# A gated linear attention kernel: first gate's sums by scans on VectorE, three products on both row halves of the array

## What was changed

The product with `cum_half` goes. The first gate's pre-activation is produced with the features on the partitions (four bf16 products of 128 columns in place of one of 512), and two scans of 256 elements on VectorE take the sums, one backwards, one forwards; a factor of 0 at each chunk's first element resets them. ScalarE's exponentials read the sums from SBUF, with the factor 1/16 in their scale. The weights `WG`, `WQKB` and `WKB` hold their second 256 columns in rows 64 to 127, and the products with them become products of 64 rows, alternating between the two halves of the array; their other operand is copied to the other 64 partitions by three new transfers a tile. The product of the outputs stays in its turn but the addition and store of a tile's result come one turn later (`LAG` 5), the products with `WQ` and `WK` and the first scores come one turn earlier, and most other operations have another place in their engine's list.

```diff
-LAG = 4
-FILL = 5
+LAG = 5
+FILL = 6
-        WQKB = sb("WQKB", [P, HD])
-        WG = sb("WG", [P, HD])
-        WKB = sb("WKB", [P, HD])
+        WQKB = sb("WQKB", [P, HD // 2])
+        WG = sb("WG", [P, HD // 2])
+        WKB = sb("WKB", [P, HD // 2])
+        HIDG = sb("HIDG", [P, P])
+        HIDK = sb("HIDK", [P, P])
+        GSUM = sb("GSUM", [P, HD + 1])
+        RESET = sb("RESET", [P, HD // 2])
...
+        by_half = C0.rearrange("p (h n t) -> p n h t", h=2, n=NP)
+        gate_sums = GSUM[:, 1:HD + 1].rearrange("p (h n t) -> p h n t", h=2, n=NP)
+        MID, MIDS, MIDD = D2[:, 0:D], F[:, 0:2, 0:D], F[:, 2:4, 0:D]
...
+            pool.memset(GSUM[:, :], 0.0)
+            pool.memset(RESET[:, :], 1.0).then_inc(s_ones, 1)
+            pool.memset(RESET[:, 0:HD // 2:DK], 0.0)
...
+        def z_features():
+            r = slice(0, len(Z_SLABS) * GR)
+            for p in range(NP):
+                last = pe.matmul(by_half[:, p], ZW[r, 0, cols(p)], ZS[r, 0, :], start=True, stop=True)
+            return last
+        def half_pairs(out, w, *srcs):
+            for p in range(NP // 2):
+                for n, src in enumerate(srcs):
+                    r = slice(DK * n, DK * n + DK)
+                    last = pe.matmul(out[:, n, cols(p)], w[r, cols(p)], src[r, :], start=True, stop=True)
+            return last
+        def half_rows(out, x0, x1, w):
+            for n, src in enumerate((x0, x1)):
+                r = slice(DK * n, DK * n + DK)
+                last = pe.matmul(out[:, n, :], src[r, :], w[r, :], start=True, stop=True)
+            return last
...
         def pe_tiles
-            pairs(D0, lambda k, p: LS3[d % 2][:, 0, cols(p)], lambda k: cum_half).then_inc(s_d_g1_ps, 1)
-            pairs(D2, lambda k, p: WQKB[:, cols(p)], lambda k: HQ[d % 2][:, :]).then_inc(s_d_q2_ps, 1)
+            half_pairs(MIDD, WQKB, HQ[d % 2], HQ[d % 2]).then_inc(s_d_q2_ps, 1)
-            pairs(C0, lambda k, p: WG[:, cols(p)], lambda k: HID2[:, :]).then_inc(s_c_zg_ps, 1)
+            half_pairs(MIDS, WG, HID2, HIDG).then_inc(s_c_zg_ps, 1)
-            z_product(0).then_inc(s_c_z0_ps, 1)
+            z_features().then_inc(s_c_z0_ps, 1)
-            pe.matmul(C0, HID1[:, :], WKB[:, :], start=True, stop=True).then_inc(s_c_k2_ps, 1)
+            half_rows(MIDS, HIDK, HID1, WKB).then_inc(s_c_k2_ps, 1)
...
         def dve_tiles
+            dve.tensor_tensor(OUT[:, :], MID, X1B[e % 2][:, :], ALU.add).then_inc(s_e_out, 1)
...
+            dve.wait_ge(s_c_ls, c + 1)
+            dve.tensor_tensor_scan(GSUM[:, 0:HD // 2][:, ::-1], RESET[:, :], LS3[c % 2][:, 0, 0:HD // 2][:, ::-1], 0.0, ALU.mult, ALU.add).then_inc(s_d_scan0, 1)
...
+            dve.wait_ge(s_d_scan0, c + 1)
+            dve.tensor_tensor_scan(GSUM[:, HD // 2 + 1:HD + 1], RESET[:, :], LS3[c % 2][:, 0, HD // 2:HD], 0.0, ALU.mult, ALU.subtract).then_inc(s_d_scan1, 1)
...
         def act_tiles
-            act.wait_ge(s_d_g1_ps, d + 1)
-            act.activation(EP[:, :], D0, ACT.Exp).then_inc(s_d_exp1, 1)
-            act.activation(EN1[:, :], D0, ACT.Exp, scale=-1.0).then_inc(s_d_exp1, 1)
+            act.wait_ge(s_d_scan1, d + 1)
+            act.activation(halves(EN1), gate_sums, ACT.Exp, scale=-1.0 / NORMALIZER).then_inc(s_d_exp1, 1)
+            act.activation(halves(EP), gate_sums, ACT.Exp, scale=1.0 / NORMALIZER).then_inc(s_d_exp1_y, 1)
...
         def sp_tiles
+            sp.dma_start(HIDG[DK:P, :], HID2[0:DK, :]).then_inc(s_c_hidg, 16)
+            sp.dma_start(HIDK[0:DK, :], HID1[DK:P, :]).then_inc(s_c_hidk, 16)
+            sp.dma_start(HQ[c % 2][DK:P, :], HQ[c % 2][0:DK, :]).then_inc(s_c_hqd, 16)
```

More of the change, by code:

```diff
@@ L286, in program @@
         s_c_hidden = sem("c_hidden")
+        s_c_hidg = sem("c_hidg")
+        s_c_hidk = sem("c_hidk")
         s_c_logit_ps = sem("c_logit_ps")
+        s_c_v_ps = sem("c_v_ps")
         s_c_zparts = sem("c_zparts")
@@ L344, in program @@
         s_d_norm = sem("d_norm")
+        s_e_rms = sem("e_rms")
         s_d_stated = sem("d_stated")
[L346 to L349, removed]
+        s_e_rmsog = sem("e_rmsog")
+        s_e_y_ps = sem("e_y_ps")
+        s_e_out = sem("e_out")
+        s_e_store = sem("e_store")
         LOW = 2 ** DIGIT - 1
@@ L402, in program @@
         s_zeros = sem("zeros")
+        s_ones = sem("ones")
         s_frame = sem("frame")
@@ L461, in pool_pads @@
             pool.memset(CREST[:, :, :, :], 0.0)
+            pool.memset(GSUM[:, :], 0.0)
+            pool.memset(RESET[:, :], 1.0).then_inc(s_ones, 1)
+            pool.wait_ge(s_ones, 1)
+            pool.memset(RESET[:, 0:HD // 2:DK], 0.0)
             pool.memset(COUNTI[:, :], 0)
             pool.memset(WEIGHT[:, PICKS - 1:PICKS], 0.0)
[L464 to L467, removed]
+            pool.memset(EXPS[:, :, NKV:NPAD, :], 0.0).then_inc(s_pads, 1)
         def pool_ones():
@@ L751, in z_product, with halves @@
             return pe.matmul(C0, ZS[r, g, :], ZW[r, g, :], start=True, stop=True)
+        def z_features():
[3 more added lines that the diff above has]
+            return last
+        def halves(a):
+            return a[:, :].rearrange("p (n h t) -> p h n t", n=NP, h=2)
         def v_product(xmt):
@@ L826, in state_outputs, with ffn_out, pe_first_tiles @@
             return last
-        def ffn_out():
+        def ffn_out(out, og):
             for p in range(NP):
-                last = pe.matmul(D1[:, D:2 * D], OG[:, p, :], WO[:, p, :], start=p == 0, stop=p == NP - 1)
+                last = pe.matmul(out, og[:, p, :], WO[:, p, :], start=p == 0, stop=p == NP - 1)
             return last
-        def pe_first_tiles(l, a, b, c, d):
+        def pe_first_tiles(l, a, b, c, d, e):
+            if c == 0:
+                pe_v_rest()
+            if d >= 0:
+                pe.wait_ge(s_c_sigm, d + 1)
+                pe.wait_ge(s_d_q1, d + 1)
+                gate_products(LS3[d % 2], CUME[d % 2]).then_inc(s_d_g2_ps, 1)
@@ L972, in pe_first_tiles @@
             if b >= 0:
+                pe.wait_ge(s_b_ot, 4 * b + 4)
+                transposes(TA, flat(OT[:, :, :]), GROUPS).then_inc(s_b_ot_ps, 1)
+            if c >= 0:
+                pe.wait_ge(s_c_hidk, 16 * c + 16)
+                pe.wait_ge(s_c_by_label, c + 1)
+                half_rows(MIDS, HIDK, HID1, WKB).then_inc(s_c_k2_ps, 1)
+                if c == 0:
+                    pe.wait_ge(s_vall, 2)
+                    pe.wait_ge(s_w3, 80)
+                if c >= 1:
+                    pe.wait_ge(s_d_stated, c)
+                pairs(D1, lambda k, p: WQ[:, k, cols(p)], lambda k: XMT[c % 2][:, k, :], KD).then_inc(s_d_q1_ps, 1)
+            if b >= 0:
                 pe.wait_ge(s_b_out, 2 * b + 2)
                 transposes(TA, ON[:, :], KD).then_inc(s_b_ont_ps, 1)
+            if a >= 0:
+                if a == 0:
+                    pe.wait_ge(s_tables, 1)
+                    pe.wait_ge(s_pads, 1)
+                    pe.wait_ge(s_kt, 3)
+                if a % TPB == 0:
+                    pe.wait_ge(s_batch[a // TPB % 2], batch_loaded(a // TPB))
+                pe.wait_ge(s_a_qslabs, 48 * a + 48)
+                scores(a, 0).then_inc(s_b_scores, 1)
             if d >= 0:
-                dense_kv_products(V[d % 2]).then_inc(s_d_kvd_ps, 1)
-            if c >= 0:
-                pe.wait_ge(s_c_by_label, c + 1)
-                pe.matmul(C0, HID1[:, :], WKB[:, :], start=True, stop=True).then_inc(s_c_k2_ps, 1)
+                if d == 0:
+                    pe.wait_ge(s_wo, 1)
+                pe.wait_ge(s_e_rmsog, d + 1)
+                ffn_out(MID, OG).then_inc(s_e_y_ps, 1)
             if b >= 0:
@@ L1011, in pe_tiles @@
             transposes(C0, XM[:, :], KD).then_inc(s_c_xmt_ps, 1)
-            pairs(D2, lambda k, p: WQKB[:, cols(p)], lambda k: HQ[d % 2][:, :]).then_inc(s_d_q2_ps, 1)
+            exp_transposes(EXPS[:, 0]).then_inc(s_b_exps_ps, 1)
+            scores(b, 1).then_inc(s_b_scores, 1)
             pe.wait_ge(s_c_xmt, a - 1)
             q_product().then_inc(s_a_q_ps, 1)
-            pe.wait_ge(s_d_exp2, 2 * d + 2)
+            pe.wait_ge(s_c_hqd, 16 * d + 16)
+            pe.wait_ge(s_d_k1, d + 1)
+            pe.wait_ge(s_d_en2, d + 1)
+            half_pairs(MIDD, WQKB, HQ[d % 2], HQ[d % 2]).then_inc(s_d_q2_ps, 1)
+            pe.wait_ge(s_a_qt, c + 3)
+            hidden(XMT[c % 2]).then_inc(s_c_hidden_ps, 1)
             transposes(D0, flat(K2[d % 2][:, :, :]), NP).then_inc(s_d_k2t_ps, 1)
@@ new lines, in pe_tiles, with pe_last_tiles @@
+            ffn_out(MID, OG).then_inc(s_e_y_ps, 1)
+            pairs(D1, lambda k, p: WQ[:, k, cols(p)], lambda k: XMT[c % 2][:, k, :], KD).then_inc(s_d_q1_ps, 1)
+            if l < TILES:
+                pe.wait_ge(s_c_soft, 6 * l - 16)
+                transposes(spare, XN[:, :], KD).then_inc(s_a_xt_ps, 1)
+            pe.wait_ge(s_e_out, c)
+            pairs(D2, lambda k, p: WK[:, k, cols(p)], lambda k: XMT[c % 2][:, k, :], KD).then_inc(s_d_k1_ps, 1)
+        def pe_last_tiles(l, a, b, c, d, e):
```

(117 more changed lines are left out.)

1523 lines of the change are left out of this document (726 added, 797 removed).

## The program it belongs to

```python
x = x + cross_attention(layernorm(x), ctx, idx)      # 16 heads, 64 picks out of 154 keys
# then, on layernorm(x), 8 heads of 64, chunks of 64 tokens:
q1 = x @ Wq * scale;   k1 = x @ Wk;   v = x @ Wv
q2 = x @ Wqa @ Wqb * scale
k2 = softmax(x @ Wka @ Wkb)
gk1 = log_sigmoid(x @ Wg1a @ Wg1b + bg1) / 16
gk2 = log_sigmoid(x @ Wg2a @ Wg2b + bg2) / 16
def chunk_gla(q, k, v, gk):
    g = jnp.cumsum(gc, axis=1)            # over the tokens of a chunk
    qg = qc * jnp.exp(g);  kg = kc * jnp.exp(-g)
    A = einsum(qg, kg) * tril;  o_intra = A @ v
    # S = S * exp(g_last) + k_out^T v ;  o_inter = qg @ S
o = chunk_gla(q1, k1, v, gk1) + sum over 4 experts of chunk_gla(q2*fac, k2*fac, v, gk2*mask)
g = x @ Wga @ Wgb
o = rmsnorm(o) * norm_w * silu(g)
x = x + o @ Wo
```

## Where the time went without the edit

| what | before |
|---|---|
| median of 3 runs | 1186.25 us (1185.54 to 1187.19) |
| time of the profiled execution | 1185.8 us |
| its span | 1184.5 us |
| busy in the span: TensorE matmul | 1127.1 us (95%) |
| busy: VectorE | 988.8 us (83%) |
| busy: ScalarE | 903.2 us (76%) |
| busy: GpSimd | 673.1 us (57%) |
| chain that ended last, share of TensorE | 75% |

### One profiled run, no edit

One profiled execution on the slowest core, in us unless ns is written; L12 is line 12 of the kernel. 1 busy time (PEld: TensorE's weight loads), 2 busy tenths in 40 slices (PEclk: granted clock), 3 DMA queues, 4 the chain that ended last, 5 costly groups with the idle time before them and its releaser, 6 DMA issues.

```text
span 1184.5 us, 30782 instructions
## 1 busy us (share of the span) xinstructions
PE 1127.1 (95%) x11936; PEld 918.7 (78%) x11936; DVE 988.8 (83%) x2729; ACT 903.2 (76%) x2290; POOL 673.1 (57%) x706
## 2 busy tenths in 40 slices
PE   3779999999999999999999999999999999999986
PEld 2557888887888888788888877888888788888764
DVE  4667998888989898898988888998988899988542
ACT  2587878878887778878778887878788788887751
POOL 4365655566555456665555666555566655555453
PEclk9689999999999999999999999999999999999998
DMA  6332122122212222222122122212212221222011
GB/s 166 132 112 57 45 63 60 49 57 80 58 40 55 59 58 54 67 60 64 48 62 58 40 65 66 65 37 78 61 43 56 57 61 40 55 55 53 16 26 24
DMA packets 79177, 71.14 MB, mean 60 GB/s; under 512 B 33017, under 2 KB 63679, under 8 KB 79030
## 3 DMA queue, kind: packets, MB, share of 16 engines
q1 hardware_dynamic: 78598, 68.22, 22.1%
q10 hardware_dynamic: 432, 0.95, 0.2%
HBM read 37.89 MB, written 13.94 MB: 44 GB/s over the span
## 4 chain that ended last, share of the span: by engine, by line
PE 75%; ACT 12%; POOL 3%; DMA 3%; SPq 3%; DVE 2%; issue 1%; DVEq 0%; POOLq 0%
PE F L391 16%; PE TM L714 6%; PE F L767 5%; PE F L794 4%; PE F L830 4%; PE F L755 4%; PE F L385 4%; PE TM L385 3%; PE SA L702 3%; PE TM L721 3%; PE F L778 3%; PE F L1072 2%; PE F L811 2%; PE TM L731 2%; ACT ZABS L1851 2%; PE F L737 2%
## 5 line engine op out<-in xcount | busy, mean ns | idle before, releaser
L784 POOL TENSOR_TENSOR DEC<-EG 128x20 f32<-128x20 f32 x28 | 7.7, 275 | 278.1 <-DMA EG<-EGP 278.1
L709 DVE CUSTOM_DVE_ANT_0 SA<-SA,LNC 128x154 f32<-128x154 f32 x512 | 146.2, 347 | 12.5 <-PE SA L702 12.3
L695 DVE TENSOR_REDUCE PACKED<-HOT 128x19 int32<-128x1216 bf16 x64 | 92.3, 1442 | 0.3
L714 PE MATMUL TM<-CONST,EXPS 128*128 128x128 f32 x512 | 91.4, 302 | 1.1 <-ACT OT L1705 0.8
L2115 POOL TENSOR_TENSOR LS<-LS,ZABS 128x1024 f32<-128x1024 f32 x28 | 66.6, 2378 | 36.7 <-ACT ZABS L1858 36.7
L714 PEld LDWEIGHTS TM<-CONST,EXPS 128*128 128x128 f32 x512 | 72.1, 209 | 10.9 <-issue 4.8
L709 DVE DVE_READ_ACCUMULATOR2_ANT MAXS<- 128x1 f32 x512 | 72.2, 141 | 0.0
L2100 POOL TENSOR_TENSOR QM<-QD,ISEXPT 128x1024 f32<-128x1024 f32 x28 | 66.4, 2372 | 1.7 <-DMA QD<-QG 1.7
L1428 DVE TENSOR_TENSOR STATE<-STATE,F 128x512 f32<-128x512 f32 x28 | 19.3, 688 | 56.8 <-PE F L824 56.8
L2104 POOL TENSOR_TENSOR QM<-QD,ISEXPT 128x1024 f32<-128x1024 f32 x28 | 66.4, 2372 | 0.0
L2103 POOL TENSOR_TENSOR AT<-AT 128x1024 f32<-128x1024 f32 x28 | 66.4, 2370 | 0.0
(11 more groups left out here) (528 smaller groups left out, 3891.8 us busy)
## 6 DMA issues: line engine op xcount, KB each, us to landing
QD<-QG SPq DMA_DIRECT2D x128, 128.0 KB, 2.4
QS<-q_dram SPq DMA_DIRECT2D x64, 192.0 KB, 3.4
q_dram<-QPARTS SPq DMA_DIRECT2D x32, 192.0 KB, 2.1
XA<-x_dram SPq DMA_DIRECT2D x32, 128.0 KB, 2.2
QS<-q_dram SPq DMA_DIRECT2D x32, 128.0 KB, 2.4
XB<-x_dram SPq DMA_DIRECT2D x32, 128.0 KB, 3.2
out_dram<-OUT SPq DMA_DIRECT2D x32, 128.0 KB, 1.7
EG<-EGP SPq DMA_DIRECT2D x128, 4.0 KB, 1.8
```

Of the source, the lines that this page charges most:

```text
L695: return dve.tensor_reduce(PACKED[:, r], HOT[:, r, :], AX.X, ALU.add)
L709: last = dve.tensor_tensor_reduce(s, s, LNC[t % 2][:, :], -1.0, LARGE, ALU.add, ALU.min, out[:, h:h + 1])
L714: pe.transpose(TA[:, cols(hh)], exps[:, 0:P, hh], ident)
```

## Expected

The prediction took TensorE to bound the kernel before and VectorE the kernel after: a turn falls from 34.3 to 32.9 us, 30 x 1.45 = 43 us less, giving 1143 us, between 1115 and 1170.

## On the chip

New time over old: 0.9584, so faster.

| | before | after |
|---|---|---|
| median | 1186.55 us (4 runs) | 1137.18 us (1136.61 to 1137.62, 4 runs) |
| ratio | | 0.9584, 95% interval 0.9568 to 0.9601 |
| time of the profiled execution, span | 1185.8 us, 1184.5 us | 1137.37 us, 1135.8 us |
| busy: TensorE, VectorE, ScalarE, GpSimd | 1127.1, 988.8, 903.2, 673.1 us | 1077.7, 978.7, 933.8, 686.0 us |
| a steady turn | 34.34 us | 32.96 us |

The kernel became 49 us faster.

What follows compares the result with a forecast made beforehand.

Steps and rivals of the forecast that it cites:

- The term for TensorE's saving: On TensorE, gate product gone (1.10 us), two half-row products (0.48 each), a third (0.66): 2.7 us a turn less, leaving 31.5.
- the bf16 product even: On TensorE, turning the bf16 gate product into four narrow ones was taken to cost no more and no less.
- VectorE takes the bound over: Two scans, 0.4 to 0.7 us each, bring VectorE to 31.6 to 32.2 us a turn, above TensorE's 31.5.
- The waits: VectorE's idle 3.5 us a turn mostly removed; 0.8 to 1 us of waits left in a turn of 32.9 us.
- The new order was counted only as removing waits of VectorE: New order and later output addition should remove most, not all, of VectorE's 3.5 us idle a turn, mostly behind TensorE.
- strongest way to the other side: Scans of 1.5 us each and three late copies hold the turn at 34.9 us, about 1204 us; chance of slower 0.08.
- Fill and drain: Outside the steady turns, the fill and the extra, nearly empty last turn were taken as even within 10 us.

## Review

### Why the prediction was right, and where its steps were wrong

The main cause of the measured outcome is that TensorE, busy for over 99% of a steady turn before and after (820.9 of 824.2 us in 24 turns before, 785.2 of 791.0 after), has less to do. Taken apart by runs: the kernel before took about 1186 us; the new order with the old work on all engines 1172.35; that with the gate's product gone and the three products on half rows, but without scans, 1127.98; and with the scans, 1137.18. So the order gave 13 us (with the three copies, the narrow bf16 products and the exponentials' reading from SBUF in it), TensorE's smaller work 44, and the scans took 9 back. Put back one at a time in the kernel after, the gate's product cost 16.5 us and the full rows 10.8: 27 together, not 44, since part of each went into the pause ahead of the second gate's product that the scans bring (0.32 and 0.17 us a turn). The size was foretold well (1143 us in a range of 1115 to 1170, a turn of 32.9 us where 32.96 was measured), but steps that missed in opposite directions cancelled, so that the number came so near is in part luck.

**The term for TensorE's saving was mis-sized.** The prediction took 2.7 us a turn: 1.10 for the gate's product, 0.48 each for two products and 0.66 for the third. It was worked out from the busy time of each group, in which the last matmul's way through the array counts though the next group runs beneath it. From start to start the gate's product cost 0.93 us, and the three products fell by 0.25, 0.25 and 0.29, 1.7 us in all, with the bf16 product even, as foretold (0.32 and 0.33 us); TensorE's busy time fell from 34.2 to 32.7 us a turn, 1.5 us. Four half-row products of 128 columns take 0.64 us, not 0.58: the profile's records start in pairs, one on each half of the array, and of the four pairs the first and the last take 0.2 us each and those between 0.11. The group whose row the prediction had divided has eight pairs (1.09 us from start to start), so the dear first and last weigh half as much in its mean. Two products of 256 columns side by side take 0.67, not 0.47. And about 0.10 us more is paid by a neighbour at a change between full and half rows: with these products on all rows again, the group ahead of one fell from 1.03 to 0.93 us and the one behind it from 0.99 to 0.90. That put the kernel at 1147.99 us, so the half rows are worth 11 us, where the prediction's terms, 1.62 us a turn, stood for some 50. The Trainium skill says of this in "TensorEngine Tiling (Array Packing)", Key Properties, that a change of tiling mode drains TensorE. The trace fits, with 0.09 to 0.10 us at the three neighbours where the change can be read off; no run shows the drain itself.

**"VectorE takes the bound over" missed as a sum and held at one place.** The prediction added the scans, 0.4 to 0.7 us each, to VectorE's 30.8 us and came to 31.6 to 32.2 us a turn, just over TensorE's. The scans took 0.67 and 1.00 us, yet VectorE worked 724.6 us in 24 turns (210.5 to 1001.5 us), 30.2 us a turn, less than before. What shrank are small operations that had taken long without doing more: the router's selection on 4 elements went from 1.48 to 0.22 us, the four that unpack the counts from 2.23 to 0.92. At their old places most of them ran beside GpSimd's operations and ended with them. Against that, the normalisation of the input went from 0.41 to 1.17 us at its new place. So over the turn TensorE stayed the bound. But VectorE's list from the addition to the state up to Q1, 10.9 us without a gap, ends 0.14 us ahead of the second gate's product on TensorE, and there both decide: without the scans the kernel took 1127.98 us, with each scan done twice 1181.70, so that 1.7 us more on VectorE a turn lengthened the turn by 1.35 us, though VectorE idles 2.8 us of it elsewhere.

**The waits were placed on the wrong engine.** The prediction put 0.8 to 1 us of waits a turn on top of VectorE's sum, which leaves TensorE, at 31.5 us, idle for 1.4 us of a turn of 32.9. Measured in the 24 turns, VectorE idles 32.96 - 30.2 = 2.8 us, far more, and TensorE is without a matmul for (791.0 - 785.2) / 24 = 0.24 us, far less. TensorE's 1.2 us more of work and 1.2 us less of idle time than foretold are the two misses that cancelled.

**The new order was counted only as removing waits of VectorE, but it carries the change.** With the scans in place of the product in the old order, behind the output's addition, the kernel took 1218.77 us, 2.9% more than before: VectorE's list is too full there to end Q1 in time, and TensorE waited 1.1 us a turn for Q1. The prediction's strongest way to the other side, slow scans and late copies that hold the turn at 34.9 us, came close to what happened in that kernel (35.42 us), but by the scans' place: each took 0.67 to 0.68 us there. Late copies did not come: in the whole run of the kernel after, TensorE's matmuls waited 1.1 us for one of them. Other places in the old order were not tried.

**Fill and drain gave a little more than was left for them.** The prediction had 30 turns of 1.45 us, 43 us, and fill and drain even within 10 us; 27 intervals of 1.38 us are 37 us, and the turns of fill and drain gave 11.5 us more.

### What to carry to other kernels

Where TensorE is full, read what a group of matmuls costs from the start of the group to the start of the next, neighbours included, not from its busy time; and before a product is split onto half the rows, add what the change of the row mode costs both neighbours. Alone between full-row groups, a short product gains almost nothing (0.05 of 0.25 us here); next to a group that works on 64 columns, so that the form changes anyway, it kept nearly all of its gain (0.41 us). Work moved to an engine with idle time is free only in the part of the turn where that engine idles: look for the stretch in which its list has no gap and something waits at its end, and put the new work outside it. Run the new order with the old work as well, since a gain of the order is easily booked to the operation that was changed with it.

### What the runs showed of the hardware that was not expected

A small operation of VectorE can take almost seven times as long by the place where it stands in the list. The router's selection on 4 elements, in 24 turns of the kernel before (first fence) and of the kernel after (second fence; busy us, mean ns):

```profile
L1410 DVE SCALAR_TENSOR_TENSOR VALS<-LOGIT,RT,CONST 128x4 f32<-128x4 f32 x24 | 35.4, 1477 | 0.8
```
```profile
L1493 DVE SCALAR_TENSOR_TENSOR VALS<-LOGIT,RT,CONST 128x4 f32<-128x4 f32 x24 | 5.2, 216 | 0.0
```

In the kernel before, GpSimd's addition (first fence) ran from 655.09 to 657.45 us, and VectorE's selection on 4 elements (second fence) started at 656.22 and ended at 657.47, just behind it. In the other steady turns it lasted between 1.25 and 1.9 us and ended 0.02 to 0.03 us behind the same addition each time:

```profile
655.09 2.36 POOL L2103 TENSOR_TENSOR AT<-AT 128x1024 f32<-128x1024 f32 x1
```
```profile
656.22 1.25 DVE L1410 SCALAR_TENSOR_TENSOR VALS<-LOGIT,RT,CONST 128x4 f32<-128x4 f32 x1
```

In the kernel after, the normalisation and the second scan (second fence) end 0.16 us and 0.55 us behind an operation of GpSimd (first fence) that had started ahead of them:

```profile
669.27 1.27 POOL L2203 TENSOR_TENSOR SG<-SG,LS 128x512 f32<-128x512 f32 x1
...
675.79 0.73 POOL L2172 TENSOR_TENSOR LNC<-LN,OFF 128x154 f32<-128x154 f32 x1 [0.73 <-ACT LN L1946]
```
```profile
669.44 1.26 DVE L1504 TENSOR_SCALAR XN<-XA,MV,RSTD 128x256 f32<-128x256 f32 x1 [0.21 <-ACT RSTD L1927]
...
676.07 1.00 DVE L1529 TENSOR_TENSOR_SCAN GSUM<-RESET,LS 128x256 f32<-128x256 f32 x1
```

The same scan repeated right behind itself, in the run with the scans twice, took 0.667 us on average against 1.000 for the first, so the 0.33 us are not the scan's own. The normalisation gives the reverse case as well: in three steady turns it started 0.13 us ahead of GpSimd's product, took 0.40 us, and the product took 1.41 us in place of 1.27. But not every operation of GpSimd holds a scan up: the first scan of a turn starts 0.26 us behind one on one operand of bfloat16 (`OFF`, 0.76 us as recorded) and takes its 0.67 us.

The Trainium skill, "SBUF — State Buffer", section "SBUF: two separate sides", calls the ports that VectorE and GpSimd share an exclusive lock, held for a whole instruction. The traces agree for the selection (1.48 against 0.22 us), the normalisation (1.17 against 0.41) and the second scan (1.00 against 0.67), and not for the first scan beside `OFF`; no run took GpSimd's operation away by itself.

A scan of 256 float32 elements took 0.67 us where an elementwise operation of that size took 0.39 to 0.40 and one of 512 elements 0.67 to 0.69. As an estimate from these rows, 256 elements more cost about 0.28 us elementwise and the fixed part is about 0.12, so the scan's elements take 0.55, twice as long. The Trainium skill, "DVE: opcode table, instruction layouts, handler registers and perf-mode slots", section 6, says that this scan runs at half throughput; the trace agrees.
